# Third tile of the value sum in two 64-column tiles of the array, and another order of transposes and projection on TensorE

**Profiler page.** The page is one execution under the profiler, slowest core; times in us unless marked ns, Lnnn a source line. Parts: engine busy times, 40 slices in busy tenths (PEclk is TensorE's granted clock), DMA queues, the critical chain, the costliest instruction groups (busy, mean ns, idle before and its releaser), DMA issues.

```text
span 3653.8 us, 97707 instructions
## 1 busy us (share of the span) xinstructions
PE 3404.2 (93%) x34016; PEld 2918.9 (80%) x34016; DVE 2894.0 (79%) x10984; ACT 2671.1 (73%) x8160; POOL 2219.2 (61%) x4002
## 2 busy tenths in 40 slices
PE   4479999999999999999999999999996999999998
PEld 2259999999999999999999999999984666666665
DVE  4459999999999999999999999999994454544543
ACT  1048888888888888888888888888873555555554
POOL 1025666666666666666666666666664667666666
PEclk8689999999999999999999999999998999999999
DMA  6584112112112112112112112112102344434433
GB/s 210 206 290 127 37 44 49 38 42 50 37 40 53 38 39 53 38 39 54 38 38 54 38 38 55 37 37 55 25 16 57 64 68 71 68 65 66 67 55 39
DMA packets 275937, 231.50 MB, mean 63 GB/s; under 512 B 86281, under 2 KB 261818, under 8 KB 271866
## 3 DMA queue, kind: packets, MB, share of 16 engines
q1 hardware_dynamic: 180218, 185.84, 18.9%
q0 software_dynamic: 95232, 39.41, 7.4%
HBM read 151.57 MB, written 77.97 MB: 63 GB/s over the span
## 4 chain that ended last, share of the span: by engine, by line
PE 51%; DVE 33%; issue 7%; POOL 3%; ACT 3%; DMA 2%; SPq 1%; DVEq 0%; POOLq 0%; ACTq 0%
PE banks L532 13%; PE banks L640 8%; PE banks L735 6%; PE banks L596 6%; DVE PT L1009 5%; DVE L L1001 5%; DVE banks L987 4%; PE banks L578 4%; DVE L L998 3%; PE banks L604 3%; PE banks L624 2%; PE banks L617 2%; DVE OT L1168 2%; DVE OT L1171 2%; POOL out L1374 1%
## 5 line engine op out<-in xcount | busy, mean ns | idle before, releaser
L1286 POOL TENSOR_SCALAR P<-P,rinv,nreg 98x98 f32<-98x98 f32 (+1 forms) x1536 | 824.3, 545 | 680.6 <-DVE rinv L1026 674.4
L640 PE MATMUL banks<-wo,OT 128*98 128x192 f16 x6912 | 636.9, 247 | 20.6 <-DVE OT L1171 20.1
L842 ACT ACTIVATE P<-banks,nm 98x98 f32<-98x98 f32 (+1 forms) x1536 | 569.9, 378 | 115.1 <-DVE nm L987 114.3
L1374 POOL DMA_INDIRECT out<-stream,desti x256 | 484.8, 1894 | 260.3 <-ACT stream L923 184.4
L596 PE MATMUL banks<-XT,L 128*98 128x98 f16 (+1 forms) x7680 | 627.6, 229 | 1.6 <-DVE L L1001 1.1
L823 ACT ACTIVATE L<-xT,q 128x196 f16<-128x196 f32 x1536 | 617.7, 452 | 9.3
L640 PEld LDWEIGHTS banks<-wo,OT 128*98 128x98 f16 x6912 | 583.5, 124 | 35.0 <-DVE OT L1171 34.8
L532 PE MATMUL banks<-zT,w13t 128*128 128x490 f16 x2560 | 566.7, 370 | 12.6 <-DVE w2t L969 11.6
L578 PE MATMUL banks<-wtok,X 96*98 96x192 f32 x2048 | 544.6, 375 | 0.7 <-DVE hbuf L1070 0.7
L596 PEld LDWEIGHTS banks<-XT,L 128*98 128x98 f16 x7680 | 518.0, 126 | 2.7 <-DVE L L1001 2.6
L532 PEld LDWEIGHTS banks<-zT,w13t 128*128 128x128 f16 x2560 | 242.9, 97 | 249.9 <-issue 15.3
(11 more groups left out here) (198 smaller groups left out, 6556.1 us busy)
## 6 DMA issues: line engine op xcount, KB each, us to landing
X<-x SPq DMA_DIRECT2D x384, 189.0 KB, 4.0
stream<-L_attn_wte SPq DMA_DIRECT2D x28, 1344.0 KB, 8.0
BUF<-empty SPq DMA_DIRECT2D x64, 375.2 KB
rows<-BUF SPq DMA_DIRECT2D x64, 294.0 KB
out<-hout SPq DMA_DIRECT2D x64, 147.0 KB
r<-L_ffn_w SPq DMA_DIRECT2D x64, 96.0 KB, 2.1
rows<-BUF SPq DMA_DIRECT2D x64, 81.2 KB
BUF<-zrow,sloti POOLq DMA_INDIRECT x256, 2.6
```

The costliest lines, as they stand in the source:

```text
L640: mm = pe.matmul(o, OT[:, p, op, k, R * half:R * half + R], wo[:, wp, 3 * q + k, :], start=(q == 0 and half == 0 and k == 0 and (op, wp) = ...
L842: sc.activation(P[:, h % 4, cols], banks[0:R, h % 2, cols], ACT.Exp, bias=nm[:, h % 2, half:half + 1], scale=-1.0, accum_out=sums[:, h % 4 ...
L1286: po.tensor_scalar(P[:, h % 4, cols], P[:, h % 4, cols], rinv[:, h % 4, half:half + 1], nreg[:, half:half + 1], ALU.mult, ALU.mult).then_i ...
L1374: po.indirect_dma_start(res, bass.IndirectOffsetOnAxis(ap=desti[0:size, pc, m, :], axis=0), yout[0:size, pc, m, :], None, bounds_check=N - ...
```

**Old kernel.**

| | value |
|---|---|
| time, median of 3 | 3659.09 us |
| profiled execution, own time | 3655.57 us |
| its span | 3653.8 us |
| TensorE (PE) busy | 3404.2 us, 93% |
| VectorE (DVE) busy | 2894.0 us, 79% |
| ScalarE (ACT) busy | 2671.1 us, 73% |
| GpSimd (POOL) busy | 2219.2 us, 61% |
| first and last value sum (L624) | 253 and 2751 us of the span |

**Task.**

```python
h = einsum('bnd,hd->bnh', patches, W) + b
xn = layernorm(layernorm(h)) * ln_w
Q = xn[:, None] * W_qk[None, :, None]                  # 12 heads, each E wide
attn = softmax(causal(einsum('bhse,bhte->bhst', Q, Q) / sqrt(E)))
Vv = xn[:, None] - mean(wte, axis=0)
out = einsum('bhst,bhte->bhse', attn, Vv) / arange(1, S + 1)
h = h + out.reshape(B, S, 12 * E) @ W_o.T
h = h + experts(layernorm(h))                          # top 2 of 8, capacity limited
```

**Modification.** The padded V (320 columns, zeros from 192 to 255 and a second copy of columns 128 to 191 behind them) becomes a plain V of 192 columns. The third tile of the value sum used 128-column weights, of which one half was zero, and summed both heads into all 128 partitions. Now each head has its own 64 columns of weights and writes its own 64 partitions; the matmuls of the two heads alternate. The two copies on GpSimd that filled the pad, and their semaphore, are gone. In a step of TensorE the transposes of xf move from the end of slot 10 to slot 11, ahead of the patch matmuls and the projection, and the patch matmuls move ahead of the projection.

```diff
--- before.py
+++ after.py
@@ -147,7 +147,7 @@
         pw1 = sb("pw1", [R, 6, 2])
         xn = sb("xn", [R, 2, 256])
         V32 = sb("V32", [R, 2, E])
-        V = sb("V", [R, 2, 2, 2, 320], F16)
+        V = sb("V", [R, 2, 2, 2, E], F16)
         xT = sb("xT", [128, 2, 2, TOK])
         XT = sb("XT", [128, 2, 2, 2, TOK], F16)
         L = sb("L", [128, 3, 3, TOK], F16)
@@ -241,7 +241,6 @@
         v32_done = sem("v32_done")
         vh_done = sem("vh_done")
         vl_done = sem("vl_done")
-        v_ready = sem("v_ready")
         xtp_done = sem("xtp_done")
         xt32_done = sem("xt32_done")
         xth_done = sem("xth_done")
@@ -609,7 +608,7 @@
                 pe.wait_ge(pt_lo, heads(at, 2 * q + 1))
                 wait(pe, ot_lo, 2 * pairs(at, q - 1))
                 if q == 0:
-                    pe.wait_ge(v_ready, 2 * (at.t + 1))
+                    pe.wait_ge(vl_done, at.t + 1)
                 p = q % 2
                 terms = ((0, 0), (1, 0), (0, 1))
                 oA = pOA[:, 0:2 * TOK].rearrange("p (h s) -> p h s", h=2)
@@ -618,14 +617,14 @@
                 for n, (vp, pp) in enumerate(terms):
                     pe.matmul(oA[:, :, R:TOK], V[:, at.par, vp, 1, 0:128], PT[:, p, pp, :, TOK:3 * R],
                               start=False, stop=(n == 2))
-                for hd in (0, 1):
-                    c = 128 + 64 * hd
-                    for n, (vp, pp) in enumerate(terms):
-                        pe.matmul(pOB[:, 0:TOK], V[:, at.par, vp, 0, c:c + 128], PT[:, p, pp, hd, 0:TOK],
-                                  start=(hd == 0 and n == 0), stop=False)
-                    for n, (vp, pp) in enumerate(terms):
-                        mm = pe.matmul(pOB[:, R:TOK], V[:, at.par, vp, 1, c:c + 128], PT[:, p, pp, hd, TOK:3 * R],
-                                       start=False, stop=(hd == 1 and n == 2))
+                for n, (vp, pp) in enumerate(terms):
+                    for hd in (0, 1):
+                        pe.matmul(pOB[64 * hd:64 * hd + 64, 0:TOK], V[:, at.par, vp, 0, 128:E], PT[:, p, pp, hd, 0:TOK],
+                                  start=(n == 0), stop=False)
+                for n, (vp, pp) in enumerate(terms):
+                    for hd in (0, 1):
+                        mm = pe.matmul(pOB[64 * hd:64 * hd + 64, R:TOK], V[:, at.par, vp, 1, 128:E], PT[:, p, pp, hd, TOK:3 * R],
+                                       start=False, stop=(n == 2))
                 mm.then_inc(ot_done, 1)
 
             def project(at, q):
@@ -666,23 +665,7 @@
                                 c = ab * TOK + half * R
                                 mm = pe.transpose(pSTG[:, c:c + R], xn[:, half, 128 * ab:128 * ab + 128], id32[0:R, 0:R])
                         mm.then_inc(xtp_done, 1)
-                    q = (s - 7) // 2
-                    if s % 2 and (main if q >= 0 else prev):
-                        project(at.shift(q // PAIRS), q % PAIRS)
-                    if nxt and s < 4:
-                        tok(at.shift(1), s)
-                    if nxt and s > 4 and not (isinstance(at.t, int) and at.t + 2 >= IMAGES):
-                        tok(at.shift(2), s)
-                    if prev2 and s == 5:
-
-                        a = at.shift(-2)
-                        pe.wait_ge(both_done, a.t + 1)
-                        pe.matmul(pSTG[0:R, CU:CU + 8], before[:], both[:, 0, :], start=True, stop=True)
-                        pe.matmul(pSTG[0:R, CU + 8:CU + 16], before[:], both[:, 1, :], start=True, stop=False)
-                        pe.matmul(pSTG[0:R, CU + 8:CU + 16], ones16[:], both[:, 0, :], start=False, stop=True)
-                        pe.matmul(pSTG[0:R, CU + 16:CU + 24], ones16[:], both[:, 0, :], start=True, stop=False)
-                        pe.matmul(pSTG[0:R, CU + 16:CU + 24], ones16[:], both[:, 1, :], start=False, stop=True).then_inc(cu_done, 1)
-                    if prev and s == 10:
+                    if prev and s == 11:
                         a = at.shift(-1)
                         pe.wait_ge(xf_done, 2 * (a.t + 1))
                         if nxt:
@@ -695,6 +678,22 @@
                             c = TOK + half * R
                             mm = pe.transpose(pSTG[0:64, c:c + R], xf[:, a.par, half, 128:E], id32[0:R, 0:R])
                         mm.then_inc(ftp_done, 1)
+                    if nxt and s < 4:
+                        tok(at.shift(1), s)
+                    if nxt and s > 4 and not (isinstance(at.t, int) and at.t + 2 >= IMAGES):
+                        tok(at.shift(2), s)
+                    q = (s - 7) // 2
+                    if s % 2 and (main if q >= 0 else prev):
+                        project(at.shift(q // PAIRS), q % PAIRS)
+                    if prev2 and s == 5:
+
+                        a = at.shift(-2)
+                        pe.wait_ge(both_done, a.t + 1)
+                        pe.matmul(pSTG[0:R, CU:CU + 8], before[:], both[:, 0, :], start=True, stop=True)
+                        pe.matmul(pSTG[0:R, CU + 8:CU + 16], before[:], both[:, 1, :], start=True, stop=False)
+                        pe.matmul(pSTG[0:R, CU + 8:CU + 16], ones16[:], both[:, 0, :], start=False, stop=True)
+                        pe.matmul(pSTG[0:R, CU + 16:CU + 24], ones16[:], both[:, 0, :], start=True, stop=False)
+                        pe.matmul(pSTG[0:R, CU + 16:CU + 24], ones16[:], both[:, 1, :], start=False, stop=True).then_inc(cu_done, 1)
                     if prev2 and s == 0:
                         a = at.shift(-2)
                         pe.wait_ge(xfT_done, 2 * (a.t + 1))
@@ -1093,7 +1092,7 @@
                                          ALU.subtract).then_inc(xtl_done, 1)
                     if nxt and s == 11:
                         ve.wait_ge(vh_done, up.t + 1)
-                        ve.tensor_tensor(V[:, up.par, 1, :, 0:E], V32[:], V[:, up.par, 0, :, 0:E], ALU.subtract).then_inc(vl_done, 1)
+                        ve.tensor_tensor(V[:, up.par, 1], V32[:], V[:, up.par, 0], ALU.subtract).then_inc(vl_done, 1)
 
                     if prev2:
                         if s == 1:
@@ -1259,7 +1258,6 @@
             own(select(mask[:, R:TOK], ALU.is_ge, -1e30, 0, 1, -1, R))
             own(po.memset(before[:], 0.0))
             own(select(before[:], ALU.is_ge, 1.0, 0, 1, -1, R))
-            own(po.memset(V[:], 0.0))
             own(po.iota(iotai[:, 0:8], pattern=[[1, 8]], base=0, channel_multiplier=0))
             own(po.tensor_copy(iota8[:], iotai[:, 0:8]))
             own(po.iota(iotai[:, 0:8], pattern=[[CAP, 8]], base=0, channel_multiplier=0))
@@ -1319,11 +1317,7 @@
                     if nxt and s == 9:
                         wait_first(po, v32_done, up.t + 1)
                         wait_first(po, ot_done, PAIRS * (up.t - 1))
-                        po.tensor_copy(V[:, up.par, 0, :, 0:E], V32[:]).then_inc(vh_done, 1)
-                        po.tensor_copy(V[:, up.par, 0, :, 256:320], V32[:, :, 128:E]).then_inc(v_ready, 1)
-                    if main and s == 0:
-                        wait_first(po, vl_done, at.t + 1)
-                        po.tensor_copy(V[:, at.par, 1, :, 256:320], V[:, at.par, 1, :, 128:E]).then_inc(v_ready, 1)
+                        po.tensor_copy(V[:, up.par, 0], V32[:]).then_inc(vh_done, 1)
                     if prev and s == 0:
 
                         wait_first(po, h_done, down.t + 1)
```

**After the run.** Change in run time: -2.3%.

The kernel after takes 3575.61 us (median of 4 runs, 3574.10 to 3576.05) against 3658.63 us before. The ratio is 0.9772 with a 95% interval of 0.9756 to 0.9789: 83 us, or 2.3%, faster.

What follows compares the result with a forecast made beforehand. The prediction took TensorE to set the pace, with VectorE close behind at 38.3 us per step. TensorE would need 1.9 us less per step, of which 1.1 count; times 62 steps, 68 us less gives 3592 us, range 3540 to 3680.

Steps and rivals of the forecast that it cites:

- TensorE sets the pace, VectorE close behind: In the image steps between 600 and 2600 us, TensorE is busy 1949.7 us of 2000 and VectorE 1883.3.
- The order is worth the waits that it removes, 0.8 us per step: TensorE's waits before the xf transposes (26.3 us) and projection (13.0 us), 0.8 us per step, are mostly covered by patch matmuls.
- The two tiles stream side by side: In the value sum's third tile, two 64-column tiles run together, so the streams take 0.38 us instead of 0.77.
- A drain of 0.1 us each way: Entering and leaving the tiled arrangement may each show a drain up to 0.16 us, estimated 0.1, leaving 0.18 saved per sum.
- VectorE takes part of it back: TensorE would need 1.9 us less per step, but VectorE's work and waits limit the counted gain to 1.1 us.
- VectorE's floor of 38.3 us: Per step, VectorE's 36.9 us of work stay, with 1.4 us of waits for ScalarE: 38.3 us in all.
- the forecast of 1.1 us per step: Net gain counted on in each step after VectorE takes back part; times 62 steps, 68 us.
- The padded copies on GpSimd are worth nothing: The padded copies of V leave GpSimd, idle a third of the stretch, and bring nothing directly.
- The way to a slower kernel: Third tile takes 1.1 us without overlap or with waiting weight loads: 1.2 us more per step, 3733 us; slower: chance 0.20.

**Why the prediction was right, and where its sizes were off.**

The kernel became 83 us faster (3658.6 to 3575.6 us); forecast were 67 us (3592). Here is what it said, step by step.

**TensorE sets the pace, VectorE close behind: right.** The main cause of the gain is that TensorE pauses less, and the second that it has less to do. It was busy 97.5% of the steady stretch, and the rest was pauses. The new order alone (transposes of xf and patch matmuls ahead of the projection) removes no work; it took the kernel to 3601.7 us, 57 us less. The 64-column tiles alone remove work but no pause; they took it to 3638.5 us, 20 us less. On top of the order the tiles brought another 26 us. So about two thirds of the gain is the order of TensorE's program, and one third the tiled array; counted the other way round it is 20 us for the tiles and 63 for the order.

**The order is worth the waits that it removes, 0.8 us per step: right, slightly small.** It was 0.91 us per step (39.26 to 38.35), but the two sizes are close partly by luck, since two errors offset each other. The pauses were larger than the waits in the profile: a shown wait is only what exceeds the tail of the last matmul (its record lasts some 0.16 us beyond the point where the next can start), so at the projection 0.25 us was shown and 0.42 us lost by the starts. A third pause, before the turning of the probabilities (0.22 us shown), was left out. By starts the three cost 1.5 us per step. But they were not all removed: with the new order TensorE shows as 99.5% busy and still pauses 0.64 us per step by starts, nearly all before it turns the probabilities. With the xf transposes moved alone, a pause of 0.69 us by the starts was gone, another of 0.32 us came, and the step fell by 0.37 us (3632.1 us).

**The two tiles stream side by side: right.** Six matmuls of 196 columns pass in 0.28 us, 4.2 columns per ns, where one stream of this kernel moves 2.3. With all matmuls of one head ahead of those of the other in the program, the time was the same (3577.6 us), so the overlap doesn't need them interleaved.

**A drain of 0.1 us each way: right in size, and one term missing.** It is 90 ns in and 90 ns out. Behind it the first two score matmuls start 82 ns apart and not 46, and inside the tiles the overlap saves 354 ns and not the 385 that halving 0.77 us would give. Together 134 ns are saved per sum and not the 180 forecast, 0.80 us per step and not 1.1. This is the mis-sized term on TensorE's side: the arrangement itself gives back more than half of what the overlap earns.

**VectorE takes part of it back: right, oversized.** The prediction had TensorE need 1.9 us less and the step shorten by 1.1, so 0.8 us taken back. Measured were 1.71 us for the two parts (0.91 for the order, and 0.80 that the tiles free on TensorE), 1.31 gained and 0.40 taken back. The step of the prediction that missed was VectorE's floor of 38.3 us: its 36.9 us of work with 1.4 us of waits for ScalarE, of which only the larger was expected to shrink somewhat. The step is 37.95 us, below that floor, with the same 36.9 us of work, and both waits are gone from the stretch. The runs put both down to the order and length of TensorE's work. The larger one, for the copy of the value sum, fell from 37.4 to 17.4 us in the stretch with the xf transposes moved alone and to 15.3 us with the tiles alone. The other, for the operand L of the scores, stood behind ScalarE's own wait for the patch matmuls:

```profile
ACT X L803 <- PE banks L578: 46.8, 51, 0.9
```

Both stayed where the patch matmuls stayed behind the projection (46.6 and 31.9 us with the xf transposes moved alone, 53.2 and 38.4 us with the tiles alone) and both were gone with the whole new order. That the remaining 0.40 us hang on VectorE was shown by shortening one of its instructions from 353 to 156 ns: the step fell to 37.52 us and the kernel to 3545.0 us, with TensorE's work unchanged. So the forecast of 1.1 us per step is near 1.31 because a gain taken too large and a loss taken too large offset each other in part.

**The padded copies on GpSimd are worth nothing: right.** Put back as dead work they left the time at 3573.8 us.

**The way to a slower kernel** was tiles that don't overlap, or weight loads that wait for the matmul before them, at 3733 us. Neither occurred: the weight loads of the 64-column matmuls last 109 ns but start while the matmul before is under way, and from the second one on, the 196-column matmuls of a tile start 85 ns apart, as in the 128-column form (84 ns). Of two statements in the Trainium skill (TensorE: Matmul & The Clock Gate, The mechanism) this fits one, that a load into the background weight buffer is pulled ahead of matmuls in flight, and not the other, that a load overlaps them only when its row group differs: all these use the same 98 rows.

**What to carry to other kernels.**

When the busiest engine stands near 98%, look at the order of its program first: independent work put ahead of an instruction that waits for another engine earned 57 us here, with no work removed. Measure TensorE's pauses by the starts of its matmuls and not by its busy share: at 99.5% busy it still paused 0.64 us of a 38.35 us step here. Column tiles are worth their overlap less a way in and a way out, so put as many narrow matmuls as there are into one visit; here the ways in and out left 134 ns of the 354 ns that the overlap saved. And do not take a second engine's waits as part of its floor until you have seen whom they wait for.

**What the runs showed of the hardware that was not expected.**

- Two 64-column tiles ran at the same time even with three matmuls of one head in a row before the other's: pairs of starts 10 to 13 ns apart, the same 0.28 us for six matmuls.
- Going into the tiles cost 90 ns, coming out 90 ns and then 36 ns more between the first two matmuls behind.
- The tiles' narrower weight loads were not shorter: a median of 109 ns for 64 columns against 97 ns for the 128-column loads of the kernel before.
- Idle time of TensorE in the trace understates a pause by the tail of the matmul before it, here some 0.16 us each time, and shows a shorter pause not at all: with the new order alone the waits listed came to 0.01 us per step, the pauses by starts to 0.64.
